# TensorE's loop head moved to the first slot of an instruction block, in a recommender with attention over item histories

## The diff under test

```diff
-        def groups(eng, body):
+        def groups(eng, body, head_slot=None):
 
             for g in range(PEEL):
                 body(g, g % 2, g // 2)
-            with nc.Fori(PEEL // 2, GROUPS // 2 - 1, engines=[eng.engine], hint_back_edge=True) as t:
+            with nc.Fori(PEEL // 2, GROUPS // 2 - 1, engines=[eng.engine], hint_back_edge=True,
+                         head_slot=head_slot) as t:
                 body(2 * t, 0, t)
                 body(2 * t + 1, 1, t)
...
-            groups(pe, body)
+
+            groups(pe, body, {pe.engine: 0})
```

## The program it belongs to

```python
def _attention_pool(seq, tgt, w1, b1, w2, b2):
    t = jnp.broadcast_to(tgt[:, None, :], seq.shape)
    cat = jnp.concatenate([seq, t, seq - t, seq * t], axis=-1)
    h = jax.nn.relu(cat @ w1 + b1)
    logits = h @ w2 + b2
    w = jax.nn.softmax(logits, axis=1)
    return jnp.sum(w * seq, axis=1)
...
cand = jnp.concatenate([emb_item_id[cand_item_id], emb_item_cat[cand_item_cat]], axis=-1)
exp_seq = jnp.concatenate([emb_item_id[exp_item_id], emb_item_cat[exp_item_cat]], axis=-1)
ipv_seq = jnp.concatenate([emb_item_id[ipv_item_id], emb_item_cat[ipv_item_cat]], axis=-1)
exp_out = _attention_pool(exp_seq, cand, att_w1, att_b1, att_w2, att_b2)
ipv_out = _attention_pool(ipv_seq, cand, att_w1, att_b1, att_w2, att_b2)
x = jnp.concatenate([num_feat1[:, None], num_feat2[:, None], user, cand, exp_out, ipv_out], axis=1)
h = jax.nn.relu(_bn_eval(x @ fc1_w + fc1_b, bn1_g, bn1_b, bn1_m, bn1_v))
h = jax.nn.relu(_bn_eval(h @ fc2_w + fc2_b, bn2_g, bn2_b, bn2_m, bn2_v))
mlp_out = h @ fc3_w + fc3_b
score_logits = -jnp.log(1.0 / score[:, None] - 1.0)
return jax.nn.sigmoid(mlp_out + score_logits)
```

## Where the time went without the edit

| what | before |
|---|---|
| time, median of 3 runs | 4988.78 us (4988.02 to 5028.77) |
| the profiled execution: its own time | 5008.86 us |
| the profiled execution: its span | 5006.9 us |
| TensorE busy | 4631.8 us, 93% of the span |
| VectorE busy | 4015.5 us, 80% |
| GpSimd busy | 2617.8 us, 52% |
| ScalarE busy | 2195.2 us, 44% |
| instruction queue of the DMA engines | 829 packets, 13.58 MB |
| mean granted clock of TensorE | 0.972 |

### Profiler output for the unedited kernel

How to read it: one execution, slowest core, us unless ns; L and a number is a source line. 1 busy time by engine, 2 the same in 40 slices (tenths; PEclk the granted TensorE clock), 3 DMA queues, 4 the chain that set the end, 5 groups by cost and what they waited for, 6 DMA issues and landing times.

```text
span 5006.9 us, 233032 instructions
## 1 busy us (share of the span) xinstructions
PE 4631.8 (93%) x87194; PEld 3127.3 (62%) x87194; DVE 4015.5 (80%) x11706; ACT 2195.2 (44%) x4766; POOL 2617.8 (52%) x2593
## 2 busy tenths in 40 slices
PE   4999999999999999999999999999999999999998
PEld 2666666666666666666666666666666666666664
DVE  6888888888888788888888878888787887888771
ACT  2444444444444444444444444444444444444443
POOL 6555554555554555555455445545555555555552
PEclk9999999999999999999999999999999999999998
DMA  3234233323333333333233333333333333233331
GB/s 63 60 65 71 61 75 59 60 74 60 61 74 60 60 64 71 60 61 74 60 62 73 60 60 69 67 60 60 74 61 60 63 73 60 62 74 61 60 60 9
DMA packets 151068, 315.34 MB, mean 63 GB/s; under 512 B 92935, under 2 KB 93769, under 8 KB 133833
## 3 DMA queue, kind: packets, MB, share of 16 engines
q0 software_dynamic: 81152, 82.74, 20.1%
q1 hardware_dynamic: 69067, 218.86, 12.5%
HBM read 299.75 MB, written 1.65 MB: 60 GB/s over the span
## 4 chain that ended last, share of the span: by engine, by line
PE 69%; issue 11%; DVE 9%; POOL 4%; ACT 4%; DMA 1%; DVEq 1%; POOLq 1%; ACTq 0%; SPq 0%
PE cp L583 33%; PE hb L549 11%; PE hb L544 8%; PE lp L630 7%; DVE onehot L1091 4%; POOL rows L387 4%; PE misc L655 3%; PE lp L678 2%; PE hb L525 2%; ACT restT L887 1%; ACT prob L860 1%; DMA rows<-in_emb_item_id,idx 1%; DVE sorted_keys L980 1%; DVE keys L985 1%; PE misc L691 1%
## 5 line engine op out<-in xcount | busy, mean ns | idle before, releaser
L387 POOL DMA_INDIRECT rows<-in_emb_item_id,idx x2488 | 2550.2, 1025 | 2274.9 <-PE lp L678 1538.3
L1091 DVE TENSOR_SCALAR onehot<-cat_of,table_row 128x1536 bf16<-128x1536 f16 (+1 forms) x4096 | 2492.0, 646 | 291.7 <-PE cp L583 289.6
L583 PE MATMUL cp<-onehot,cat_parts 128*32 128x384 bf16 x49152 | 2396.3, 340 | 226.7 <-DVE onehot L1091 108.6
L583 PEld LDWEIGHTS cp<-onehot,cat_parts 128*32 128x32 bf16 x49152 | 1448.2, 98 | 1044.7 <-issue 538.8
L837 ACT ACTIVATE hid<-hb,poolT 96x400 f32<-96x400 f32 x2048 | 1040.7, 585 | 1320.8 <-PE hb L549 1320.8
L549 PE MATMUL hb<-seq_area,w_id 64*96 64x96 f32 x8192 | 624.1, 268 | 0.0
L549 PEld LDWEIGHTS hb<-seq_area,w_id 64*96 64x96 f32 x8192 | 471.4, 159 | 199.9 <-issue 131.6
L846 ACT ACTIVATE seq_area<-cp 128x384 f32<-128x384 f32 (+1 forms) x512 | 262.0, 512 | 736.8 <-PE cp L583 736.8
L1116 DVE SCALAR_TENSOR_TENSOR w_id<-prod_id,candT,wseq_id 128x96 f32<-128x96 f32 x2048 | 512.0, 308 | 0.0
L544 PE MATMUL hb<-seq_area,w_cat 32*96 32x208 f32 (+1 forms) x8192 | 483.2, 349 | 5.8 <-ACT hid L837 3.5
L630 PE MATMUL lp<-hid,w_cols 96*32 96x400 f32 x4096 | 451.1, 510 | 2.2 <-ACT hid L837 1.3
(11 more groups left out here) (118 smaller groups left out, 2126.9 us busy)
## 6 DMA issues: line engine op xcount, KB each, us to landing
cat_of<-cat_turned SPq DMA_DIRECT2D x128, 1600.0 KB
rows<-in_emb_item_id,idx POOLq DMA_INDIRECT x2488
idx_raw<-in_seq_item_id SPq DMA_DIRECT2D x128, 25.0 KB
idx_raw<-in_seq_item_cat SPq DMA_DIRECT2D x128, 25.0 KB
cat_turned<-cat SPq DMA_DIRECT2D x128, 12.5 KB
rows<-in_emb_item_id,idx_fixed POOLq DMA_INDIRECT x16
rows<-in_emb_item_cat,idx_fixed POOLq DMA_INDIRECT x16
rows<-in_emb_user,idx_fixed POOLq DMA_INDIRECT x16, 5.8
```

Source lines behind the costliest of these rows:

```text
L387: return pool.indirect_dma_start(out=dst, out_offset=None, in_=table, in_offset=bass.IndirectOffsetOnAxis(ap=at, axis=0))
L583: last = nc.tensor.matmul(cp[m % 2][s, 0:w * LANES], cat_parts[:, c, k, :], onehot[m % 2][:, c, 0:w * P].rearrange("p (l x) -> p l x", x=P ...
L1091: V.tensor_scalar(onehot[m % 2][:, c, 0:w * P], cat_of[u][:, a * P:(a + w) * P], table_row[:, c:c + 1], None, ALU.is_equal).then_inc(oneho ...
```

## Measured

The edit saved 2.7% of the run time.

| what | before | after |
|---|---|---|
| time, median | 5002.65 us (4988.02 to 5028.77, 4 runs) | 4869.81 us (4856.95 to 4875.24, 4 runs) |
| ratio to before | | 0.9725, 95% interval 0.9672 to 0.9778 |
| span of the profiled execution | 5006.9 us | 4873.3 us |
| TensorE busy | 4631.8 us | 4570.6 us |
| TensorE idle (span less busy) | 375.1 us | 302.7 us |

The kernel became 2.75% faster. The profiled span shrank by 133.6 us: TensorE was idle for 72.4 us less, and busy for 61.2 us less with the same 87194 matmuls.

A forecast was written before the change was run, and what follows sets the result against it. TensorE was taken to bound the loop. From 4989 us, the second loss (61 passes at 1.5 us, 92 us) should go and the 2.5 us at the branch stay, with 4890 us predicted, range 4730 to 5000 us.

The forecast's parts named there:

- the idle of 2.69 us at the loop's head: TensorE's wait between pooling and next pass, taken as instruction fetch after the branch back, about one for each of 61 passes.
- a second loss: 33 matmuls soon after the lookup take 3.10 us instead of 1.6; losing 1.5 us in 61 passes, 92 us, should go.
- the 2.5 us at the branch: Fetch wait at the loop's closing branch, expected to stay; if it went too, 150 us more, to 4747 us.
- the reading of one stretch: Matmuls soon after the loop's head: slowness read as a late next block joined with granted clock 0.79 against 1.00 elsewhere.
- a branch that comes to a worse slot: Closing branch moves, baring a hidden fetch: 2.5 us more per pass, 5139 or 5047 us; slower by over 1%: chance 0.14.

## Afterwards

### Why the prediction was right or wrong

The main cause of the measured outcome is the place of the loop in the blocks of 256 instructions in which it is fetched. Putting the loop's first instruction back at slot 158, where it had been, with the new code otherwise, brought the old time back: 4996.2 us, 0.9999 of the kernel before by the ratio of the runs. At slot 0 the kernel took 4869.8 us. It works above all through the time that the closing branch waits for the block of the loop's head: of the 72.4 us of idle that TensorE lost, 47.7 us lay there. That fetch took 2.4 to 2.7 us (medians), from when it began to move until the branch was done, in every kernel measured; what the position changes is how long before the branch it begins, by the medians 0.18 us before the change and 0.79 us after it, because the block that holds the closing branch now holds 184 instructions of the pass instead of 86. So the branch fell from 2.48 to 1.73 us. With the loop's first instruction at slot 80 that block held 8 instructions, the fetch began 1.01 us after the branch, and the kernel took 5154.1 us. With the hint left out at slot 0 (the instruction at the loop's head that announces the closing branch; its record starts 0.06 us after the branch back ends) it began 1.03 us after the branch, and the kernel took 5114.5 us.

Point by point:

- **That the idle of 2.69 us at the loop's head is instructions being fetched, on TensorE's path: right.** The profile had named VectorE's one-hot tile for these waits. TensorE's own record of the closing branch covers them: before the change the 61 branches took 145.5 us together, and the idle at the head was 148.0 us. The time follows them: from slot 0 to slot 80 that idle grew by 120 us and the kernel by 284 us.
- **That a second loss, of 1.5 us behind the head and put down to the next block coming late and a lower clock, goes, for 92 us: right in kind, too large.** I took the size from one pass. Over all passes, the first 66 matmuls of a pass became 0.86 us shorter (the last of them starts 3.36 us after the first where it was 4.22), about 52 us over 61 passes. Only 13.9 us of that was idle at the late block, which is gone after the change; the rest fits the time at the lower clock (0.50) in these stretches, which fell from 122 to 49 us and of which half, 36.5 us, is lost. The other passes lost less there than the one that I had looked at.
- **That the 2.5 us at the branch stays: this step failed.** The sentence was "the 2.5 us at the branch itself I expect to stay, since the target still has to be fetched". It is still fetched, but the fetch now begins 0.79 us before the branch instead of 0.18, since the change moved not only the head in its block but also the closing branch. The idle at the head fell from 148.0 to 100.3 us, 47.7 us that I had forecast as zero. These two misses, one too large by 40 us and one too small by 48, nearly cancel in the sum, so that it came near by luck: 99 us forecast, 133 us measured.
- **What the sum had no term for.** Other block boundaries fall elsewhere in the pass too. Their idle, which includes the boundary behind the head, fell from 65.5 to 33.3 us. And the lower clock had no price of its own, only a place in the reading of one stretch: TensorE's busy time fell by 61.2 us for the same matmuls, as its time at the lower clock, 0.50 of the full one, went from 287 to 169 us; half of that difference is 59 us. Before the clock fell the engine had mostly stood idle at the head: of 50 falls of the clock inside the loop, 33 began within 3 us of a pass's first instruction, after the change 16 of 27. That the shorter idle brought the clock back is argued from these counts.
- **That a branch that comes to a worse slot could cost 5047 to 5139 us: it did not happen at slot 0, but is real.** With the loop's first instruction at slot 80 the kernel took 5154.1 us.

Part of the gain did not arrive: the wait for gathered item rows grew from 35.9 to 54.2 us, probably since TensorE came to it sooner; no run tested that.

### What to carry to other kernels

In a loop whose blocks are fetched anew in each pass (here 12 or 13 of them), look at the closing branch's own record before believing the semaphore that the profile names for the idle at the head. What counted here is where the closing branch stands in its block: with 8 instructions of the pass in the last block the kernel took 5154 us, with 86 it took 4996 us, with 184 it took 4870 us. The head's own slot did not show in the fetch, which took 2.4 to 2.7 us until the branch was done at slots 0, 24, 48, 80 and 158. The hint alone was not enough: with it and 8 instructions in the last block the fetch began 1.01 us after the branch, with it and 184 instructions 0.79 us before it, and without it, with 183 instructions, 1.03 us after it. Moving the loop's first instruction alone moved the kernel between 4848 and 5154 us, so an edit that changes the number of instructions ahead of or in such a loop may move it as well; fix the slot before comparing versions.

### What the runs showed of the hardware that I had not expected

- A longer last block helped only a little beyond 184 instructions. With 208 and 232 instructions in it the branch took 1.65 and 1.43 us, with 184 it took 1.73 us; in the passes in which TensorE did not wait for item rows it took 1.76, 1.58 and 1.80 us. In these kernels the fetch of the head's block began 1.05 to 1.17 us (medians) after TensorE's last semaphore wait, and not at the entry of the block.
- TensorE's longer idle cost 1.84 times its length. When the loop's first instruction moved from slot 0 to slot 80, the idle of TensorE grew by 150.5 us and its busy time by 126.0 us for the same matmuls, with 431 us at the lower clock instead of 169.
- Without the hint a pass fetches 13 blocks although it lies in 12 (829 against 770 on the queue).
